# A factorization machine on one core: table of the dense layers moved to the end of the stream, rows at multiples of 512 bytes, sums' product after the first layer

## Chip, core and metric

One core of a Trainium2 chip runs one launch of the kernel. The metric is the device time of that launch in microseconds, as the median of several runs. All inputs lie in the chip's memory (DRAM) and are brought into the on-chip buffer (SBUF) by DMA; the output of 512 numbers is written back by DMA.

## What is computed

A batch of 512 samples with 12,500 inputs each (25.6 MB in float32) goes through a linear term, the pair term of a factorization machine with 16 factors, and a small dense network on the 16 embedded values:

```python
x_reg = input_data @ W_lin.T + b_lin
emb = input_data @ factors
sum_squared = jnp.square(emb.sum(axis=1))
squared_sum = (jnp.square(input_data) @ jnp.square(factors)).sum(axis=1)
h = jax.nn.relu(emb @ W1.T + b1)
h = jax.nn.relu(h @ W2.T + b2)
dnn_out = h @ W3.T + b3
x = x_reg + 0.5 * (sum_squared - squared_sum)[:, None] + dnn_out
x = 0.5 + jax.nn.sigmoid(x) * 5.0
```

W1 is 128x16, W2 is 64x128, W3 is 1x64.

## The kernel before

The input is transposed ahead of the launch, so that one *chunk* is 128 inputs (on the 128 partitions) by 512 samples. There are 98 chunks. With each chunk go 17 columns of weights (`W = 17`: 16 factors and the linear weight).

**What is loaded, and in which order.** SyncE (the SP queue) issues every load, in one order. (1) `first` (L162): a table `par` of 272 columns (204 columns of constants of the dense layers and of the sums, then 68 weight columns of the four chunks `ends`), then the weights and the samples of two chunks: 1364 columns, 5456 bytes in each partition. (2) 23 *groups* of four chunks (L168): each is a row of 2116 columns, 8464 bytes in each partition, 68 weight columns first and 2048 columns of samples behind them. They go into a ring of four slots in the tile `xw` (`slot_row`), which lie one behind the other behind `par`; group n uses slot n mod 4. In DRAM the rows also lie one behind the other. A load into a slot waits until the group that was there has been multiplied and squared (L165 to L167). (3) Four single chunks `ends` into the tile `xe` (L170), 2048 bytes in each partition.

**The loop** (six laps of four slots). For group n ScalarE squares columns 0 to 1279 of the samples (L191) and VectorE columns 1280 to 2047 (L238), after VectorE has squared the factors (L211) and summed them (L236). Both wait for the group's load, and for the slot of the squares to be free, which it is three groups ahead. TensorE, at step n, multiplies the squares of group n-1 (`square_products`) and then the samples of group n (`emb_products`), both into the PSUM tile `emb`. A float32 product shows as two matmuls in the trace, so that four products are x8.

**The end.** TensorE multiplies the four `xe` chunks as they land (`end_products`). The squares of the chunks `ends` are handled apart: ScalarE squares chunks 1 and 2 into `sqe`, VectorE forms `part` out of chunks 0 and 1 and later `sqe` 3. The last `end_products(3)` releases ScalarE, which copies `emb` to SBUF in four quarters (L198). On TensorE's queue there then stand, in this order: the row product of `part` into `fin` (its weights are a column of ones out of `par`), the row product of `sqe` 2 with `ge`, the first dense layer for quarters 0, 1 and 2, the product that sums the embedding (`sums`, L266), the first layer for quarter 3, the second layer for all quarters, and the remaining row products into `fin`. VectorE (quarters 0, 1) and ScalarE (2, 3) apply the first ReLU (L253, L201), ScalarE the second (L204), VectorE turns `sums` into the squared sum (`line` L256, `s2` L259). The row product of `h2_sb` closes `fin`; ScalarE's sigmoid, VectorE's scaling `y` and the store follow.

Of the kernel before, what the change touches and what calls it, by code (L numbers as in the profile page):

```python
# [7 lines left out]
ALU = mybir.AluOpType  # L8
# [3 lines left out]
P = 128  # L12
B = 512
# [15 lines left out]
XW = GROUP * B  # L29
ROW = GW + XW  # L30
RING = 4
# [22 lines left out]
C_ONE = C_PAIR + TILES  # L54
C_END = C_ONE + 1
C_ALL = C_END + ENDS * W
FIRST = C_ALL + GW + HEAD * B

ONE_LIN, ONE = 30, 31


def build(nc, first, groups, ends, out):
    with ExitStack() as ctx:
        def sb(name, shape, dt=F32):
            return ctx.enter_context(nc.sbuf_tensor(name, shape, dt))
# [4 lines left out]
        def sem(name):  # L70
            return ctx.enter_context(nc.semaphore(name))


        xw = sb("xw", [P, C_ALL + RING * ROW])
        xe = sb("xe", [P, ENDS, B])
# [3 lines left out]
        part = sb("part", [P, 2, B])  # L79
        fsqe = sb("fsqe", [P, ENDS, E])  # L80
        ge = sb("ge", [P, ENDS])
# [4 lines left out]
        par = xw[:, 0:C_ALL]  # L86
# [17 lines left out]

        loaded = [sem(f"loaded{r}") for r in range(RING)]
        end_loaded = [sem(f"end_loaded{t}") for t in range(ENDS)]
        pick_cleared = sem("pick_cleared")
# [27 lines left out]
        def slot_row(r, a, b):  # L135
            return xw[:, C_ALL + r * ROW + a:C_ALL + r * ROW + b]

        def factors(row):
            return row.rearrange("p (c k) -> p c k", k=W)[:, :, 0:E]

        def samples(r, a, b):
            return slot_row(r, GW + a, GW + b)

        def quarter(q):
            return slice(q * BLOCK, (q + 1) * BLOCK)
# [14 lines left out]
        @block.sync  # L160
        def _(sp):
            sp.dma_start(xw[:, 0:FIRST], first).then_inc(loaded[0], 16)  # L162
            for n in range(1, GROUPS):
                if n >= RING:
                    sp.wait_ge(embedded, n - RING + 1)  # L165
                    sp.wait_ge(act_squared, n - RING + 2)
                    sp.wait_ge(dve_squared, n - RING + 2)  # L167
                sp.dma_start(slot_row(n % RING, 0, ROW), groups[n - 1]).then_inc(loaded[n % RING], 16)  # L168
            for t in range(ENDS):
                sp.dma_start(xe[:, t, :], ends[t]).then_inc(end_loaded[t], 16)  # L170
            sp.wait_ge(y_done, 1)
            sp.dma_start(out.rearrange("(q b) -> q b", b=BLOCK), y[::QUAD, :]).then_inc(stored, 16)
            sp.wait_ge(stored, 16)

        @block.gpsimd
        def _(pool):
            nc.gpsimd.memset(samples(0, HEAD * B, XW), 0.0).then_inc(rest_zeroed, 1)  # L177
            nc.gpsimd.memset(gz[:, EARLY, :], 0.0).then_inc(g_done, 1)
            nc.gpsimd.memset(gz[:, 0:EARLY, :], 0.0).then_inc(squares_used, EARLY)
            nc.gpsimd.memset(sq[:, RING - 1, SHARE:XW], 0.0).then_inc(dve_squared, 1)  # L180

        @block.scalar
        def _(act):
            nc.scalar.activation(warm[:, :], nc.const_aps.tensor(0.0, (P, 1), F32), ACT.Sigmoid)  # L184
            act.wait_ge(rest_zeroed, 1)
            act.wait_ge(act_squared, 1)
            with act.Fori(0, LAPS) as lap:
                for r in range(RING):
                    act.wait_ge(loaded[r], (lap + 1) * 16)
                    act.wait_ge(squares_used, lap * RING + r + 1)  # L190
                    nc.scalar.activation(sq[:, r, 0:SHARE], samples(r, 0, SHARE), ACT.Square).then_inc(act_squared, 1)  # L191

            for t in (1, 2):
                act.wait_ge(end_loaded[t], 16)
                nc.scalar.activation(sqe[:, t, :], xe[:, t, :], ACT.Square).then_inc(end_squared, 1)  # L195
# [12 lines left out]
        @block.vector
        def _(dve):
            def factor_squares(dst, f):  # L210
                return nc.vector.scalar_tensor_tensor(out=dst, in0=f, scalar=-0.5, in1=f, op0=ALU.mult, op1=ALU.mult)  # L211
# [8 lines left out]
            dve.wait_ge(loaded[0], 16)  # L220
            factor_squares(fsqe[:, :, :], factors(par[:, C_END:C_ALL])).then_inc(end_fsq, 1)
            dve.wait_ge(end_fsq, 1)
            nc.vector.tensor_reduce(ge[:, :], fsqe[:, :, :], AX_X, ALU.add).then_inc(end_g, 1)

# [3 lines left out]
            with dve.Fori(0, LAPS) as lap:  # L228
                for r in range(RING):
                    dve.wait_ge(loaded[r], (lap + 1) * 16)  # L230
                    dve.wait_ge(squares_used, lap * RING + r + 1)  # L231
                    slot = fsq[:, r, :].rearrange("p (c k) -> p c k", k=E)
                    factor_squares(slot, factors(slot_row(r, 0, GW))).then_inc(fsq_done, 1)
# [30 lines left out]
        def _(pe):  # L264
            def add(acc, weights, data):
                return nc.tensor.matmul(acc, weights, data, start=False, stop=True, skip_group_check=True)  # L266
# [6 lines left out]
            def emb_products(r):  # L273
                for c in range(GROUP):
                    last = add(emb[QUAD * c:QUAD * c + W, :], slot_row(r, c * W, (c + 1) * W),
                               samples(r, c * B, (c + 1) * B))
                return last
# [17 lines left out]
            def by_quarters(acc, width, weights, data):  # L295

                for q in range(TILES):
                    last = add(acc[QUAD * q:QUAD * q + width, quarter(q)], weights, data[:, quarter(q)])
                return last

            def end_products(t):
                pe.wait_ge(end_loaded[t], 16)
                return by_quarters(emb, W, par[:, C_END + t * W:C_END + (t + 1) * W], xe[:, t, :])
# [46 lines left out]
            for q in range(TILES):  # L350
# [54 lines left out]
```

## Time and profile before

| | us |
|---|---|
| median of 3 runs (lowest, highest) | 75.09 (74.73, 75.14) |
| the profiled execution's own time | 75.06 |
| its span from the first to the last instruction | 73.3 |

| engine | busy us | share of the span |
|---|---|---|
| PE (TensorE) | 58.4 | 80% |
| DVE (VectorE) | 37.4 | 51% |
| ACT (ScalarE) | 35.4 | 48% |
| DMA queue of SyncE | 26.67 MB | 88.3% of 16 DMA engines' span |

The granted TensorE clock has a mean of 0.999. Matmuls are pipelined, so that PE's busy time counts overlapping work and waiting in the array. In the text, starts and durations are in us from the span's start; a group of instructions that overlap each other is one row, whose duration goes from the first start to the last end.

### The profile page before, as it was taken

What the parts mean: (1) busy time and instruction counts of PE and PEld (TensorE: products, weight loads), DVE (VectorE), ACT (ScalarE), POOL (GpSimd) and SP (SyncE); (2) the same over time, 40 slices, a digit from 0 to 9 for tenths busy, and PEclk for the clock granted to TensorE, in tenths of its full rate; (3) what the DMA queues carried; (4) which work ended last, traced back from release to release, by engine and by line L of the source; (5) the groups of instructions that cost most, each with busy time, mean ns of one, the idle gap of its engine ahead of it and who ended that gap; (6) DMA issues with size and microseconds to landing.
All of it is one profiled execution on the core that took longest, in us unless ns stands there. A gap on an engine that the chain in (4) does not pass through costs nothing.

```text
span 73.3 us, 1411 instructions
## 1 busy us (share of the span) xinstructions
PE 58.4 (80%) x523; PEld 11.0 (15%) x523; DVE 37.4 (51%) x87; ACT 35.4 (48%) x37; POOL 2.1 (3%) x8
## 2 busy tenths in 40 slices
PE   0799997798779779777977977797797789799950
PEld 0211111101001110100101010010101001035810
DVE  4645743753573375357337535733753573489610
ACT  5251642662463265256336525633652563396630
POOL 7400000000000000000000000000000000000000
PEclk9999999999999999999999999999999999999999
DMA  1999999999999999999999999999999999980000
GB/s 15 349 401 411 416 430 430 425 416 430 425 407 430 425 416 416 430 425 411 421 430 407 430 425 411 425 425 416 416 430 425 411 425 430 374 342 18 0 0 1
DMA packets 4041, 26.69 MB, mean 364 GB/s; under 512 B 452, under 2 KB 456, under 8 KB 1096
## 3 DMA queue, kind: packets, MB, share of 16 engines
q1 hardware_dynamic: 4040, 26.67, 88.3%
q8 instruction: 1, 0.02, 0.1%
HBM read 26.66 MB, written 0.00 MB: 364 GB/s over the span
## 4 chain that ended last, share of the span: by engine, by line
DMA 36%; PE 32%; DVE 25%; issue 3%; ACT 0%; DVEq 0%; SPq 0%
DMA xw<-groups 36%; PE emb L266 27%; DVE sq L238 15%; DVE fsq L211 4%; DVE gz L236 3%; PE fin L266 2%; DVE sq L218 2%; PE h L317 1%; DVE ones L215 1%; PE emb L317 1%; ACT sig L206 0%; DVE zeros L213 0%; DVE y L261 0%; PE sums L266 0%; DVEq L231 0%
## 5 line engine op out<-in xcount | busy, mean ns | idle before, releaser
L191 ACT ACTIVATE sq<-xw 128x1280 f32<-128x1280 f32 x24 | 30.5, 1271 | 32.8 <-PE emb L266 28.7
L266 PE MATMUL emb<-sq,gz 128*18 128x512 f32 x200 | 28.0, 631 | 10.3 <-DVE sq L238 9.7
L266 PE MATMUL emb<-xw 128*17 128x512 f32 x192 | 26.1, 617 | 0.1
L238 DVE TENSOR_TENSOR sq<-xw 128x768 f32<-128x768 f32 x24 | 22.8, 949 | 0.0
L211 DVE SCALAR_TENSOR_TENSOR fsq<-xw 128x64 f32<-128x64 f32 x24 | 5.4, 226 | 28.4 <-PE emb L266 27.2
L266 PEld LDWEIGHTS emb<-sq,gz 128*18 128x18 f32 x200 | 4.1, 97 | 31.9 <-ACT sq L191 30.7
L266 PEld LDWEIGHTS emb<-xw 128*17 128x17 f32 x192 | 3.5, 97 | 23.1 <-DMA xw<-groups 21.1
L236 DVE TENSOR_REDUCE gz<-fsq 128x4 f32<-128x64 f32 x24 | 5.3, 222 | 0.8
L270 PE MATMUL sums<-zeros 32*128 32x128 bf16 x1 | 0.3, 282 | 1.8 <-DVE pick L217 1.8
L184 ACT ACT_TABLE_LOAD x1 | 1.3, 1283 | 0.7 <-PEq L399 0.7
L266 PE MATMUL emb<-xe,xw 128*17 128x128 f32 x32 | 1.4, 274 | 0.0
L317 PE MATMUL h<-emb_sb,xw 128*32 128x128 f32 x32 | 1.2, 272 | 0.0
L218 DVE MEMSET sq<- 128x1280 f32 x1 | 1.1, 1125 | 0.2 <-issue 0.2
L195 ACT ACTIVATE sqe<-xe 128x512 f32<-128x512 f32 x2 | 1.2, 623 | 0.0
L266 PEld LDWEIGHTS emb<-xe,xw 128*17 128x17 f32 x32 | 0.8, 96 | 1.5 <-DMA xe<-ends 1.0
L198 ACT COPY emb_sb<-emb 128x128 f32<-128x128 f32 x4 | 0.8, 281 | 0.6 <-PE emb L266 0.6
L261 DVE TENSOR_SCALAR y<-sig 128x128 f32<-128x128 f32 x1 | 0.2, 227 | 1.5 <-ACT sig L206 1.5
L177 POOL MEMSET xw<- 128x1024 f32 x1 | 1.0, 951 | 0.3 <-POOLq L399 0.3
L211 DVE SCALAR_TENSOR_TENSOR fsqe<-xw 128x64 f32<-128x64 f32 x1 | 0.2, 226 | 1.4 <-DMA xw<-first 1.4
L201 ACT ACTIVATE h_sb<-h 128x128 f32<-128x128 f32 x2 | 0.6, 278 | 0.7 <-PE h L317 0.7
L317 PEld LDWEIGHTS h<-emb_sb,xw 128*32 128x32 f32 x32 | 0.9, 109 | 0.1
L241 DVE SCALAR_TENSOR_TENSOR part<-sqe,ge,part 128x512 f32<-128x512 f32 x1 | 0.8, 752 | 0.1
(42 smaller groups left out, 13.7 us busy)
## 6 DMA issues: line engine op xcount, KB each, us to landing
xw<-groups SPq DMA_DIRECT2D x23, 1058.0 KB, 8.8
xe<-ends SPq DMA_DIRECT2D x4, 256.0 KB, 9.2
xw<-first SPq DMA_DIRECT2D x1, 682.0 KB, 3.7
out<-y SPq DMA_DIRECT2D x1, 2.0 KB
```

The source lines that it names most:

```text
L177: nc.gpsimd.memset(samples(0, HEAD * B, XW), 0.0).then_inc(rest_zeroed, 1)
L184: nc.scalar.activation(warm[:, :], nc.const_aps.tensor(0.0, (P, 1), F32), ACT.Sigmoid)
L191: nc.scalar.activation(sq[:, r, 0:SHARE], samples(r, 0, SHARE), ACT.Square).then_inc(act_squared, 1)
L195: nc.scalar.activation(sqe[:, t, :], xe[:, t, :], ACT.Square).then_inc(end_squared, 1)
L198: nc.scalar.copy(emb_sb[:, quarter(q)], emb[:, quarter(q)]).then_inc(emb_copied[q], 1)
L211: return nc.vector.scalar_tensor_tensor(out=dst, in0=f, scalar=-0.5, in1=f, op0=ALU.mult, op1=ALU.mult)
L218: nc.vector.memset(sq[:, RING - 1, 0:SHARE], 0.0).then_inc(act_squared, 1)
L236: nc.vector.tensor_reduce(sums_at, slot, AX_X, ALU.add).then_inc(g_done, 1)
L238: nc.vector.tensor_tensor(sq[:, r, SHARE:XW], x, x, ALU.mult).then_inc(dve_squared, 1)
L241: return nc.vector.scalar_tensor_tensor(out=out, in0=a, scalar=ge[:, t:t + 1], in1=b, op0=ALU.mult, op1=op)
L266: return nc.tensor.matmul(acc, weights, data, start=False, stop=True, skip_group_check=True)
L317: last = nc.tensor.matmul(acc[first + u:first + u + QUAD, 0:BLOCK], par[:, weights + u:weights + u + QUAD], data, start=True, stop=True)
```

## The change

Three things are done at once.

1. `first` loses the 204 columns of constants: it holds the samples of its two chunks, their weights and the weights of the `ends` chunks, 1160 columns. The constants become an input of their own, `params`, which is loaded into a tile of its own (`par`, 816 bytes in each partition) after the four `ends`. ScalarE waits for it before the second ReLU, VectorE before `line`, and TensorE before the row product of `part`.
2. A group's row holds the samples first and the weights behind them. In DRAM each row takes 2176 columns (8704 bytes, 17 times 512), of which 2116 are loaded; slots in SBUF have the same stride, and small tiles are moved ahead of `xw`. Slot 0 is now the last of the ring in SBUF.
3. TensorE multiplies `sqe` 2 ahead of `part`, and the product for `sums` stands after the first layer of all four quarters.

```diff
-ROW = GW + XW
+ROW = XW + GW
+STRIDE = -(-ROW // P) * P
...
-FIRST = C_ALL + GW + HEAD * B
+FIRST = HEAD * B + GW + ENDS * W
+END_W = (RING - 1) * STRIDE + ROW
+SPACE = -(-(END_W + ENDS * W) // P) * P
...
-        xw = sb("xw", [P, C_ALL + RING * ROW])
+        fsqe = sb("fsqe", [P, ENDS, E])
+        ge = sb("ge", [P, QUAD])
+        xw = sb("xw", [P, SPACE])
...
         def slot_row(r, a, b):
-            return xw[:, C_ALL + r * ROW + a:C_ALL + r * ROW + b]
+            at = (r - 1) % RING * STRIDE
+            return xw[:, at + a:at + b]
...
-                sp.dma_start(slot_row(n % RING, 0, ROW), groups[n - 1]).then_inc(loaded[n % RING], 16)
+                sp.dma_start(slot_row(n % RING, 0, ROW), groups[n - 1, :, 0:ROW]).then_inc(loaded[n % RING], 16)
             for t in range(ENDS):
                 sp.dma_start(xe[:, t, :], ends[t]).then_inc(end_loaded[t], 16)
+            sp.dma_start(par[:, :], params).then_inc(par_loaded, 16)
...
+            act.wait_ge(par_loaded, 16)
             for k in (0, 1):
                 act.wait_ge(h2_done, 2 * k + 2)
...
+            dve.wait_ge(par_loaded, 16)
             dve.wait_ge(sums_done, 1)
...
-            pe.wait_ge(ends_added, 1)
-            row_product(fin, lambda q: par[:, C_ONE:C_ONE + 1], quarters(part[:, 1, :]))
             pe.wait_ge(end_g, 1)
             pe.wait_ge(end_squared, 2)
             row_product(fin, lambda q: ge[:, 2:3], quarters(sqe[:, 2, :]))
-            first_layer(0)
-            first_layer(1)
-            first_layer(2)
-            pe.wait_ge(emb_copied[3], 1)
+            pe.wait_ge(par_loaded, 16)
+            pe.wait_ge(ends_added, 1)
+            row_product(fin, lambda q: par[:, C_ONE:C_ONE + 1], quarters(part[:, 1, :]))
+            for q in range(TILES):
+                first_layer(q)
             row_product(sums, lambda q: par[:, C_SUMS:C_SUMS + 2], quarters(emb_sb), 2).then_inc(sums_done, 1)
-            first_layer(3)
             for q in range(TILES):
                 second_layer(q)
```

## Rows read from the trace of the kernel before

**Rows 1.** Page, part 2: DMA busy tenths and GB/s in 40 slices of the span.
```profile
DMA  1999999999999999999999999999999999980000
GB/s 15 349 401 411 416 430 430 425 416 430 425 407 430 425 416 416 430 425 411 421 430 407 430 425 411 425 425 416 416 430 425 411 425 430 374 342 18 0 0 1
```

**Rows 2.** Timeline of DVE: start, us, instruction, idle before it; groups 1, 5 and 23.
```profile
7.65 0.23 DVE L211 SCALAR_TENSOR_TENSOR fsq<-xw 128x64 f32<-128x64 f32 x1 [1.16 <-DMA xw<-groups]
...
17.93 0.22 DVE L211 SCALAR_TENSOR_TENSOR fsq<-xw 128x64 f32<-128x64 f32 x1 [1.22 <-PE emb L266]
...
64.27 0.23 DVE L211 SCALAR_TENSOR_TENSOR fsq<-xw 128x64 f32<-128x64 f32 x1 [1.23 <-PE emb L266]
```

**Rows 3.** Stretches of the stream: busy time by engine, then PEclk, DMA share, GB/s.
```profile
core 0: us, PE busy (x) PEld busy (x) DVE busy (x) ACT busy (x) POOL busy (x), PEclk, DMA share, GB/s
6.24:8.78 2.54, 2.54 (x20) 0.43 (x16) 1.34 (x4) 1.16 (x1) 0.00 (x0) 1.00 1.01 420
...
13.96:16.50 2.54, 2.11 (x16) 0.30 (x16) 1.27 (x4) 1.24 (x2) 0.00 (x0) 1.00 1.02 427
16.50:26.79 10.29, 8.41 (x64) 1.18 (x64) 5.24 (x13) 5.08 (x5) 0.00 (x0) 1.00 1.01 421
...
47.38:57.67 10.29, 8.43 (x64) 1.18 (x64) 5.24 (x13) 5.08 (x5) 0.00 (x0) 1.00 1.01 421
...
63.52:65.46 1.94, 1.93 (x26) 0.37 (x18) 1.15 (x3) 1.20 (x2) 0.00 (x0) 1.00 1.04 400
```

**Rows 4.** DMA issues by line: count, KB each, median us from issue to landing.
```profile
xw<-first SPq DMA_DIRECT2D x1, 682.0 KB, 3.7
```

**Rows 5.** Instructions of the tile xe: its DMA issues and their landing.
```profile
L170 SPq DMA_DIRECT2D xe<-ends x4: 424/430/432, 55.8 to 57.2; - x4
...
DMA to landing us min/median/max: 9.0/9.2/9.4
```

**Rows 6.** Timeline of PEld from 64 us: the first two xe chunks, and part.
```profile
64.83 0.37 PEld L266 LDWEIGHTS emb<-xe,xw 128*17 128x17 f32 x8 [0.49 <-DMA xe<-ends]
65.45 0.13 PEld L266 LDWEIGHTS emb<-xe,xw 128*17 128x17 f32 x8 [0.25 <-DMA xe<-ends]
...
67.20 0.11 PEld L266 LDWEIGHTS fin<-part,xw 128*1 128x1 f32 x8 [0.27 <-DVE part L241]
```

**Rows 7.** Timeline of PE after the stream.
```profile
67.20 0.40 PE L266 MATMUL fin<-part,xw 128*1 128x128 f32 x8
67.42 0.40 PE L266 MATMUL fin<-sqe,ge 128*1 128x128 f32 x8
67.64 0.84 PE L317 MATMUL h<-emb_sb,xw 128*32 128x128 f32 x24
68.29 0.40 PE L266 MATMUL sums<-emb_sb,xw 128*2 128x128 f32 x8
68.51 0.40 PE L317 MATMUL h<-emb_sb,xw 128*32 128x128 f32 x8
...
70.19 0.40 PE L266 MATMUL fin<-h_sb,xw 128*1 128x128 f32 x8
```

**Rows 8.** Timeline of ACT after the stream.
```profile
67.27 0.77 ACT L198 COPY emb_sb<-emb 128x128 f32<-128x128 f32 x4 [0.59 <-PE emb L266]
...
68.98 0.28 ACT L201 ACTIVATE h_sb<-h 128x128 f32<-128x128 f32 x1 [0.16 <-PE h L317]
...
69.77 0.37 ACT L204 ACTIVATE h_sb<-emb,xw 128x128 f32<-128x128 f32 x1 [0.18 <-PE emb L317]
```

**Rows 9.** Timeline of DVE after the stream.
```profile
66.39 0.75 DVE L241 SCALAR_TENSOR_TENSOR part<-sqe,ge,part 128x512 f32<-128x512 f32 x1
...
68.76 0.41 DVE L256 TENSOR_SCALAR line<-sums,xw 128x128 f32<-128x128 f32 x1
69.21 0.29 DVE L259 TENSOR_TENSOR s<-sums,line 128x128 f32<-128x128 f32 x1
```

More of the change, by code:

```diff
@@ L54, with build @@
 C_ONE = C_PAIR + TILES
-C_END = C_ONE + 1
-C_ALL = C_END + ENDS * W
-FIRST = C_ALL + GW + HEAD * B
+C_ALL = C_ONE + 1
+FIRST = HEAD * B + GW + ENDS * W
+END_W = (RING - 1) * STRIDE + ROW
+SPACE = -(-(END_W + ENDS * W) // P) * P
 ONE_LIN, ONE = 30, 31
-def build(nc, first, groups, ends, out):
+def build(nc, first, groups, ends, params, out):
     with ExitStack() as ctx:
@@ L79, in build @@
         part = sb("part", [P, 2, B])
-        fsqe = sb("fsqe", [P, ENDS, E])
-        ge = sb("ge", [P, ENDS])
         sq = sb("sq", [P, RING, XW])
@@ L85, in build @@
         gz = sb("gz", [P, RING, GROUP * ROWS])
-        par = xw[:, 0:C_ALL]
         pick = sb("pick", [1, P], BF16)
@@ L90, in build @@
         warm = sb("warm", [P, 1])
+        par = sb("par", [P, C_ALL])
         emb_sb = sb("emb_sb", [P, B])
@@ L105, in build @@
         loaded = [sem(f"loaded{r}") for r in range(RING)]
+        par_loaded = sem("par_loaded")
         end_loaded = [sem(f"end_loaded{t}") for t in range(ENDS)]
@@ L141, in samples @@
         def samples(r, a, b):
-            return slot_row(r, GW + a, GW + b)
+            return slot_row(r, a, b)
+        end_weights = xw[:, END_W:END_W + ENDS * W]
         def quarter(q):
@@ L161, in _ @@
         def _(sp):
-            sp.dma_start(xw[:, 0:FIRST], first).then_inc(loaded[0], 16)
+            sp.dma_start(xw[:, END_W + ENDS * W - FIRST:END_W + ENDS * W], first).then_inc(loaded[0], 16)
             for n in range(1, GROUPS):
@@ L176, in _ @@
         def _(pool):
-            nc.gpsimd.memset(samples(0, HEAD * B, XW), 0.0).then_inc(rest_zeroed, 1)
+            nc.gpsimd.memset(samples(0, 0, XW - HEAD * B), 0.0).then_inc(rest_zeroed, 1)
             nc.gpsimd.memset(gz[:, EARLY, :], 0.0).then_inc(g_done, 1)
@@ L220, in _ @@
             dve.wait_ge(loaded[0], 16)
-            factor_squares(fsqe[:, :, :], factors(par[:, C_END:C_ALL])).then_inc(end_fsq, 1)
+            factor_squares(fsqe[:, :, :], factors(end_weights)).then_inc(end_fsq, 1)
             dve.wait_ge(end_fsq, 1)
-            nc.vector.tensor_reduce(ge[:, :], fsqe[:, :, :], AX_X, ALU.add).then_inc(end_g, 1)
+            nc.vector.tensor_reduce(ge[:, 0:ENDS], fsqe[:, :, :], AX_X, ALU.add).then_inc(end_g, 1)
             dve.wait_ge(rest_zeroed, 1)
@@ L232, in _ @@
                     slot = fsq[:, r, :].rearrange("p (c k) -> p c k", k=E)
-                    factor_squares(slot, factors(slot_row(r, 0, GW))).then_inc(fsq_done, 1)
+                    factor_squares(slot, factors(slot_row(r, XW, ROW))).then_inc(fsq_done, 1)
                     dve.wait_ge(fsq_done, lap * RING + r + 1)
@@ L274, in emb_products @@
                 for c in range(GROUP):
-                    last = add(emb[QUAD * c:QUAD * c + W, :], slot_row(r, c * W, (c + 1) * W),
+                    last = add(emb[QUAD * c:QUAD * c + W, :], slot_row(r, XW + c * W, XW + (c + 1) * W),
                                samples(r, c * B, (c + 1) * B))
@@ L302, in end_products @@
                 pe.wait_ge(end_loaded[t], 16)
-                return by_quarters(emb, W, par[:, C_END + t * W:C_END + (t + 1) * W], xe[:, t, :])
+                return by_quarters(emb, W, end_weights[:, t * W:(t + 1) * W], xe[:, t, :])
             def row_product(acc, weights, data, width=1):
@@ L371 @@
     full = looped + ENDS * P
-    groups = np.concatenate([
-        weights[:looped].reshape(GROUPS - 1, GROUP, P, W).transpose(0, 2, 1, 3).reshape(GROUPS - 1, P, GW),
-        xt[:looped].reshape(GROUPS - 1, GROUP, P, B).transpose(0, 2, 1, 3).reshape(GROUPS - 1, P, XW)], axis=2)
+    groups = np.zeros((GROUPS - 1, P, STRIDE), np.float32)
+    groups[:, :, 0:XW] = xt[:looped].reshape(GROUPS - 1, GROUP, P, B).transpose(0, 2, 1, 3).reshape(GROUPS - 1, P, XW)
+    groups[:, :, XW:ROW] = weights[:looped].reshape(GROUPS - 1, GROUP, P, W).transpose(0, 2, 1, 3).reshape(GROUPS - 1, P, GW)
@@ L375 @@
     ends = np.ascontiguousarray(xt[looped:full]).reshape(ENDS, P, B)
     first = np.zeros((P, FIRST), np.float32)
+    first[:, FIRST - ENDS * W:FIRST] = weights[looped:full].reshape(ENDS, P, W).transpose(1, 0, 2).reshape(P, ENDS * W)
+    params = np.zeros((P, C_ALL), np.float32)
     for q in range(0, P, QUAD):
-        first[q:q + E, C_W1:C_W1 + H1] = np.asarray(L0_rec_W1).T
-        first[q:q + E, C_SUMS] = 1
-        first[q + E:q + ROWS, C_SUMS + 1] = 1
-        first[q, C_A] = 0.5
-        first[q + 1, C_B] = 1
@@ L384 @@
-        first[q:q + 2, C_PAIR + q // QUAD] = 1
-    first[ONE, C_W1:C_W1 + H1] = np.asarray(L0_rec_b1)
-    first[:, C_W2:C_W2 + H2] = np.asarray(L0_rec_W2).T
-    for h in range(2):
-        first[h * H2:(h + 1) * H2, C_W3 + h] = np.asarray(L0_rec_W3)[0]
-        first[h * H2:(h + 1) * H2, C_B2] = np.asarray(L0_rec_b2)
-    first[ONE_LIN, C_SUMS + 1] = np.asarray(L0_rec_b_lin)[0]
-    first[ONE, C_SUMS + 1] = np.asarray(L0_rec_b3)[0]
-    first[:, C_ONE] = 1
-    first[:, C_END:C_ALL] = weights[looped:full].reshape(ENDS, P, W).transpose(1, 0, 2).reshape(P, ENDS * W)
+        params[q:q + E, C_W1:C_W1 + H1] = np.asarray(L0_rec_W1).T
@@ new lines @@
+        params[q:q + E, C_SUMS] = 1
+        params[q + E:q + ROWS, C_SUMS + 1] = 1
+        params[q, C_A] = 0.5
+        params[q + 1, C_B] = 1
+        params[q:q + 2, C_PAIR + q // QUAD] = 1
+    params[ONE, C_W1:C_W1 + H1] = np.asarray(L0_rec_b1)
+    params[:, C_W2:C_W2 + H2] = np.asarray(L0_rec_W2).T
+    for h in range(2):
+        params[h * H2:(h + 1) * H2, C_W3 + h] = np.asarray(L0_rec_W3)[0]
+        params[h * H2:(h + 1) * H2, C_B2] = np.asarray(L0_rec_b2)
+    params[ONE_LIN, C_SUMS + 1] = np.asarray(L0_rec_b_lin)[0]
@@ L394 @@
+    params[ONE, C_SUMS + 1] = np.asarray(L0_rec_b3)[0]
+    params[:, C_ONE] = 1
     for c in range(HEAD):
         x, w = xt[full + c * P:full + (c + 1) * P], weights[full + c * P:full + (c + 1) * P]
-        first[:len(x), C_ALL + c * W:C_ALL + (c + 1) * W] = w
-        first[:len(x), C_ALL + GW + c * B:C_ALL + GW + (c + 1) * B] = x
+        at = HEAD * B + (GROUP - HEAD + c) * W
+        first[:len(x), c * B:(c + 1) * B] = x
+        first[:len(x), at:at + W] = w
     nc = bacc.Bacc("TRN2", target_bir_lowering=False, num_devices=1)
-    arrays = {"first": first, "groups": groups, "ends": ends}
+    arrays = {"first": first, "groups": groups, "ends": ends, "params": params}
```

## The prediction, made before the changed kernel was run

> **What bounds the kernel now.** I read the page's slices first. The 16 DMA engines are busy in nine tenths or more from the second slice to the 35th, at 401 to 430 GB/s [rows 1]; the last five slices hold hardly any transfer. So there are two stages: a stream of some 63 us and a tail of dependent small work.
>
> Next, who sets the pace of the stream? The timeline shows VectorE beginning group 1 at 7.65 and group 23 at 64.27 [rows 2]: (64.27 - 7.65) / 22 = 2.574 us for a group. Most of these rows name TensorE as releaser. That is a coincidence of time: by the code L211 waits for the load and for `squares_used`, and the latter is three groups ahead. A group is 128 x 8464 bytes = 1.0834 MB, and 1.0834 MB in 2.574 us is 421 GB/s, just what the stretches of the stream show from 16.50 to 57.67, at a DMA share of 1.01 [rows 3]. The transfers are the bound. The engines follow: in a stretch of four groups (10.29 us) VectorE is busy 5.24, ScalarE 5.08 and TensorE 8.4 by a measure that counts overlap [rows 3].
>
> The third view is the timeline of the tail. After the last chunk TensorE, ScalarE and VectorE hand each other quarters, and the end is set by a chain: first layer of quarter 3 (68.51), its ReLU on ScalarE (68.98), second layer, second ReLU (69.77), closing product (70.19) [rows 7, 8]. What comes behind it (sigmoid, `y`, store) is not touched.
>
> **Part 1, the table of constants leaves `first`.** 204 columns are 816 bytes in each of 128 partitions, 104 KB. At the stream's 421 GB/s [rows 3] that is 0.25 us by which `first`, and so everything queued behind it, lands earlier. Nothing else hides there: the transfers are the bound from the first one on. Gain 0.25.
>
> The table comes back behind `ends`, where it must land before TensorE asks for it. The last `xe` chunk is issued at 57.2 and lands at most 9.4 later, at 66.6 [rows 5]. The table is issued directly behind it, 9 us ahead of its use, so its issue (0.43 us) costs nothing. Its transfer, at the 400 GB/s at which the 2048-byte rows run [rows 3], takes 0.26 us; its rows are shorter, so I allow twice that. It lands at 66.9 to 67.1 in the old frame of time. TensorE asks for it after `sqe` 2, for `part`, at about 67.2: `part` itself ends at 66.39 + 0.75 = 67.14 [rows 9]. Cost nothing; the cover is the last two `end_products` and the row product of `sqe` 2. When the cover is gone, everything on TensorE's queue waits, the whole first layer with it. The waits put on ScalarE and VectorE come later still and stand where those engines idle.
>
> A rule speaks against this part. The Trainium skill's "SBUF — State Buffer", section on the DMA setup-cost knee, has every transfer pay a roughly fixed 2 us that doesn't scale with bytes, and advises one large transfer over several. By that fit the table would take an estimated 2.24 us. Here two `xe` chunks reach TensorE at 64.83 and 65.45 [rows 6], 0.62 us apart for 256 KB, so that a transfer queued behind another shows no such fixed part. What it would do if it held is a rival below.
>
> **Part 2, rows at multiples of 512 bytes.** Instructions and bytes stay the same: 23 loads of 128 rows of 8464 bytes. What may change is the pace of a row. An 8464-byte row is 16 x 512 + 272, so in DRAM every row now starts at another remainder, and every slot in SBUF too. The trace has two hints on what that costs.
>
> First, the engines can take these very rows faster. In the stretch 13.96 to 16.50 they read 427 GB/s, in all later ones 421 [rows 3]. Yet VectorE's starts were already 2.57 us apart ((17.93 - 7.65) / 4) [rows 2]: the landings never ran at the 427 pace, which is 2.537 us for a group. I read this as reads that first run ahead and are then held back by slower writes into SBUF.
>
> Second, the `xe` chunks, whose rows start at multiples of 512 bytes in DRAM and lie in one block with a row of 2048 bytes, land every 0.62 us [rows 6], which is 423 GB/s, though they have four times as many rows for a byte and are read at 400 [rows 3]. So aligned rows land faster than they are read, and unaligned ones more slowly than they can be read. With all rows aligned the reads should set the pace, at 427.
>
> The gain would be 22 intervals x (2.574 - 2.537) = 0.81 us. The bounds: best is the page's best recurring slice, 430 GB/s [rows 1], 2.520 us for a group, 22 x 0.054 = 1.2 us. Worst is a loss: the slowest full stretch, 420 [rows 3], is 2.580 us, 22 x 0.006 = 0.13 us. I take 0.81, since a stretch of the same rows shows it and the `xe` rows name a reason. Compute has the room: ScalarE and VectorE are under 55% busy, and TensorE's squares of group n, which now end about when group n+1 lands, would end some 0.04 us after it, which delays nothing that adds up.
>
> The Trainium skill's "DMA: Bandwidth & Descriptors", section on how a descriptor splits into AXI transactions, says that a descriptor that starts off a 256-byte boundary fetches the bytes below its start as well. For a mean start of 120 bytes that is an estimated 1.4% of a row and would give about the same gain, but it would have held the 13.96 to 16.50 stretch at 421 too, and the row says 427; so I rest the term on the rows.
>
> **Part 3, the order in the tail** (old frame of time, without the shifts above). A row product or a quarter of the first layer takes 0.22 us of TensorE's queue (67.20 to 67.42 to 67.64; 24 matmuls from 67.64 to 68.29) and ends 0.40 after its start [rows 7]. TensorE idled 0.27 until 67.20 for `part` [rows 6]. `sqe` 2 now goes into that gap, at about 67.0, and `part` at 67.22. The first layer then waits for ScalarE's first copy: 67.27 + 0.28 = 67.55 (a copy is taken as long as the ReLU of the same shape) [rows 8], so it begins at about 67.6 instead of 67.64; its four quarters end their issue at 68.48, and quarter 3 begins at 68.26 instead of 68.51. That moves its ReLU from 68.98 to 68.73, the second ReLU from 69.77 to 69.52, and the closing product from 70.19 to 69.94: 0.25 us.
>
> What is late next is the squared sum. `sums` moves from 68.29 to 68.48, hence `line` from 68.76 to 68.95 and the end of `s2` from 69.50 to 69.69 [rows 9]. The row product of `s2` needs a start of 0.05 and an issue of 0.22, so the closing product can't start before 69.96. Gain 70.19 - 69.97 = 0.22. The bounds: 0.25 where `s2` is a little earlier; nothing where TensorE takes the interleaved products as slowly as today.
>
> **Sum.** 0.25 + 0.81 + 0.22 = 1.28 us. From the profiled execution's 75.06 that gives 73.8. This execution lies within the runs shown (74.73 to 75.14, median 75.09). About 0.5% (0.4 us) is what a measurement here can tell from no change.
>
> **Rivals.**
> Alignment does nothing (the change doesn't do what it says in its second part). For it: the 427 stretch had unaligned rows, and a state of the memory may explain both paces. Then only 0.25 + 0.22 remain: 74.6, with the loss bound and no tail gain up to 74.9. Chance 0.2.
> The table comes late (slower). A transfer that finds the queue empty pays more: `first`, 682 KB, needs 3.7 us from issue to landing [rows 4], where 421 GB/s would need 1.66, so 2.0 us over. If the table paid this behind `ends`, it would land 2.3 us after the last chunk, at 68.9 in the old frame instead of 66.9; `part` would start at 68.95 and the first layer at 69.2 instead of 67.6, 1.6 us late: 73.8 + 1.6 = 75.4. This begins to cost once the table lands over 0.3 us later than I have it, and makes the kernel slower than before from 1.6. Against it: 0.62 us between queued chunks. Chance 0.05.
> The aligned rows collide: rows that all start at the same remainder could meet at one bank or port and run slower than today. The kernel loses from 2.595 us for a group on (22 x 0.021 eats 0.47). Nothing in the trace shows it, and the `xe` rows speak against it. At 2.61 it would be 75.06 - 0.47 + 22 x 0.036 = 75.4. Chance 0.04.
> More than I have: reads get faster as well, 430 GB/s or above: 73.4. Chance 0.08.
>
> **How the numbers follow.** The forecast, alignment at or near the 427 pace, has the remaining 0.63: 73.8, from 73.5 to 74.2 by partial gains. The range goes from the best bound (73.4) to the no-alignment case at 74.7; outside lie the slower rivals (0.09), the upper end of the no-alignment case (0.06) and some 0.04 below. Faster by over 0.5% (under 74.7): 0.63 + 0.08 + two thirds of the 0.2 = 0.84. Within: 0.08. Slower: the two slower rivals, some of it within, 0.08.
>
> **What would show it.** Part 1: `first` at 580 KB lands 0.25 earlier; `part` and the first layer wait for copies or `part`, not for the table's DMA. Part 2: VectorE's L211 starts 2.54 apart in the whole stream, and the stretches at 427 GB/s; 2.57 and 421 would refute it. Part 3: the first layer's four quarters run without `sums` among them, ScalarE's ReLU of quarter 3 directly behind that of quarter 2, and `s2` ends just before the closing product; if the closing product waits for `s2` long, the gain shrinks. The prediction is wrong if the pace of a group doesn't move, or if a wait on the table's DMA heads the tail.

## The result and the profile after

| | before | after |
|---|---|---|
| median us (lowest, highest) | 75.07 (74.73, 75.14) | 74.43 (74.36, 74.53) |
| profiled execution, its span | 75.06, 73.3 | 74.40, 72.6 |

The ratio is 0.9926, interval [0.9907, 0.9946]: 0.64 us faster, where 1.28 was forecast. The time lies in the range, but near its end, at the case "alignment does nothing".

The timeline of the changed kernel shows where the gain is and where it is not. VectorE's L221 is the old L211; groups 1, 3 and 23, then the tail:

```profile
6.96 0.23 DVE L221 SCALAR_TENSOR_TENSOR fsq<-xw 128x64 f32<-128x64 f32 x1 [0.72 <-DMA xw<-groups]
...
12.20 0.22 DVE L221 SCALAR_TENSOR_TENSOR fsq<-xw 128x64 f32<-128x64 f32 x1 [1.24 <-PE emb L277]
...
63.77 0.23 DVE L221 SCALAR_TENSOR_TENSOR fsq<-xw 128x64 f32<-128x64 f32 x1 [1.24 <-PE emb L277]
...
66.51 0.42 PE L277 MATMUL fin<-sqe,ge 128*1 128x128 f32 x8
...
66.79 0.40 PE L277 MATMUL fin<-part,par 128*1 128x128 f32 x8
67.08 0.81 PEld L328 LDWEIGHTS h<-emb_sb,par 128*32 128x32 f32 x32 [0.19 <-ACT emb_sb L207]
67.08 1.08 PE L328 MATMUL h<-emb_sb,par 128*32 128x128 f32 x32
...
67.98 0.40 PE L277 MATMUL sums<-emb_sb,par 128*2 128x128 f32 x8
68.02 0.50 ACT L210 ACTIVATE h_sb<-h 128x128 f32<-128x128 f32 x2 [0.47 <-PE h L328]
...
68.53 0.41 DVE L267 TENSOR_SCALAR line<-sums,par 128x128 f32<-128x128 f32 x1 [0.43 <-PE sums L277]
...
69.02 0.37 ACT L214 ACTIVATE h_sb<-emb,par 128x128 f32<-128x128 f32 x1
69.31 0.11 PEld L277 LDWEIGHTS fin<-s,par 128*1 128x1 f32 x8 [0.42 <-DVE s L270]
69.31 0.40 PE L277 MATMUL fin<-s,par 128*1 128x128 f32 x8
...
69.53 0.40 PE L277 MATMUL fin<-h_sb,par 128*1 128x128 f32 x8
```

Group 3 of the kernel before:

```profile
12.79 0.23 DVE L211 SCALAR_TENSOR_TENSOR fsq<-xw 128x64 f32<-128x64 f32 x1 [1.24 <-PE emb L266]
```

- **Start:** group 1 begins at 6.96 instead of 7.65 [rows 2], 0.69 earlier; 0.25 was worked out.
- **Pace:** (63.77 - 12.20) / 20 = 2.579 us for a group. Before: (64.27 - 12.79) / 20 = 2.574, with group 23 from [rows 2]. Forecast was 2.537. Group 23 is only 0.50 earlier, at 63.77.
- **Tail:** from group 23 to the closing product 69.53 - 63.77 = 5.76, before 70.19 - 64.27 = 5.92 [rows 2, 7]: 0.16 gained of 0.22.

The 0.50 by which group 23 starts earlier and the 0.16 of the tail make up the 0.66 between the two profiled executions. The stretches of the stream say the same as the pace, 420 GB/s where the forecast wanted 427 (columns as in [rows 3]):

```profile
16.50:26.79 10.29, 8.40 (x68) 1.18 (x64) 5.25 (x12) 5.08 (x4) 0.00 (x0) 1.00 1.01 420
...
47.38:57.67 10.29, 8.38 (x68) 1.18 (x64) 5.24 (x12) 5.08 (x4) 0.00 (x0) 1.00 1.01 420
```

Part 6 of the changed kernel's page (issue, KB, us to landing) has the table land as long after its issue as the chunks ahead of it:

```profile
xe<-ends SPq DMA_DIRECT2D x4, 256.0 KB, 9.3
xw<-first SPq DMA_DIRECT2D x1, 580.0 KB, 3.5
par<-params SPq DMA_DIRECT2D x1, 102.0 KB, 9.3
```

### The profile page after: what moved, and what is told of

Its sections match the earlier page's. It is cut to its first block, busy times and chain, and to the rows that moved or that the text cites. A ratio compares the mean times of both kernels' runs of the same rounds, so it can differ in the third digit from the quotient of the medians.

```text
span 72.6 us, 1415 instructions
## 1 busy us (share of the span) xinstructions
PE 57.4 (79%) x523; PEld 11.0 (15%) x523; DVE 37.4 (51%) x87; ACT 35.3 (49%) x37; POOL 2.1 (3%) x8
## 4 chain that ended last, share of the span: by engine, by line
DMA 59%; DVE 17%; PE 17%; issue 2%; ACT 0%; DVEq 0%; SPq 0%
DMA xw<-groups 59%; PE emb L277 14%; DVE sq L248 8%; DVE fsq L221 2%; DVE gz L246 2%; PE fin L277 2%; DVE sq L228 2%; PE h L328 1%; DVE ones L225 1%; DVE line L267 1%; DVE s L270 0%; ACT sig L216 0%; DVE zeros L223 0%; PE sums L277 0%; DVE y L272 0%
## 5 line engine op out<-in xcount | busy, mean ns | idle before, releaser
L277 PE MATMUL emb<-sq,gz 128*18 128x512 f32 x200 | 27.2, 614 | 10.3 <-DVE sq L248 9.7
L221 DVE SCALAR_TENSOR_TENSOR fsq<-xw 128x64 f32<-128x64 f32 x24 | 5.4, 225 | 28.1 <-PE emb L277 25.9
L328 PE MATMUL h<-emb_sb,par 128*32 128x128 f32 x32 | 1.1, 276 | 0.0
L328 PEld LDWEIGHTS h<-emb_sb,par 128*32 128x32 f32 x32 | 0.8, 109 | 0.2 <-ACT emb_sb L207 0.2
L221 DVE SCALAR_TENSOR_TENSOR fsqe<-xw 128x64 f32<-128x64 f32 x1 | 0.2, 226 | 1.1 <-DMA xw<-first 1.1
L251 DVE SCALAR_TENSOR_TENSOR sqe<-xe,ge 128x512 f32<-128x512 f32 x1 | 0.7, 747 | 0.0
```

The costliest lines, as they stand in the source:

```text
L251: return nc.vector.scalar_tensor_tensor(out=out, in0=a, scalar=ge[:, t:t + 1], in1=b, op0=ALU.mult, op1=op)
L328: last = nc.tensor.matmul(acc[first + u:first + u + QUAD, 0:BLOCK], par[:, weights + u:weights + u + QUAD], data, start=True, stop=True)
```

## The experiments

In all of them *pace* is the time between VectorE's starts (L211 of the kernel before) of groups 3 and 23, over 20.

**One part at a time.** First the table alone, rows and order as before (TensorE waits for the table where it takes `part` first):

```diff
-FIRST = C_ALL + GW + HEAD * B
+EW = ENDS * W
+FIRST = EW + GW + HEAD * B
...
+            sp.dma_start(par[:, :], params).then_inc(par_loaded, 16)
```

> Only the table moves behind the ends; rows and order stay. Theory N (alignment is worth nothing): first lands 0.25 us earlier, group 23 too, the order of the tail costs as before: 74.8 us. Theory S (the changed kernel's further 0.3 us at the start comes from the shorter first transfer, whose start leaves the DMA engines less apart): group 3 begins on VectorE at about 12.2, 74.5 us. VectorE's pace stays at 2.574 in both.

74.55 us, before 74.98, ratio 0.9946 [0.9929, 0.9962]. Group 1 at 7.08, group 3 at 12.19, pace (63.49 - 12.19) / 20 = 2.565. The larger gain at the start belongs to the table's move. In the old order the table is late by a little (timeline of PEld):

```profile
66.48 0.13 PEld L270 LDWEIGHTS fin<-part,par 128*1 128x1 f32 x8 [0.18 <-DMA par<-params]
```

Then the alignment alone, the table still in `first` (behind the weights of `ends`), the old order:

```diff
+FIRST = HEAD * B + GW + ENDS * W + C_ALL
...
+        par = xw[:, PAR:PAR + C_ALL]
```

> Only the rows and tiles move to multiples of 512 bytes; the table stays in first, the order stays. Theory N: pace of a group 2.574 to 2.579, no gain: 75.1 us. Theory A (alignment helps only at the start, where single packets are slow): group 3 begins on VectorE at about 12.45, 74.8 us. The forecast's step (pace 2.537) would give 74.3.

74.89 us, ratio 0.999 [0.9979, 1.0001]. Group 1 at 7.62, pace (64.34 - 12.77) / 20 = 2.579. The alignment alone gives nothing that is clear of the noise, neither at the start nor in the stream.

Then the order alone:

```diff
-            pe.wait_ge(ends_added, 1)
-            row_product(fin, lambda q: par[:, C_ONE:C_ONE + 1], quarters(part[:, 1, :]))
...
+            for q in range(TILES):
+                first_layer(q)
             row_product(sums, ...)
-            first_layer(3)
```

> Only TensorE's order in the tail changes; the table is there from the start. The working of the forecast gives 0.22 us: 74.85. If the wait for the squared sum that the changed kernel shows is what limits, 0.16 to 0.2: 74.9. If the order gives nothing by itself: 75.1.

74.76 us, ratio 0.9968 [0.9956, 0.998], so 0.22 us with 0.15 to 0.33 as the interval. Its timeline:

```profile
68.47 0.40 PE L266 MATMUL sums<-emb_sb,xw 128*2 128x128 f32 x8
...
69.73 0.40 PE L266 MATMUL fin<-s,xw 128*1 128x128 f32 x8
69.95 0.40 PE L266 MATMUL fin<-h_sb,xw 128*1 128x128 f32 x8
```

And VectorE's in the same kernel:

```profile
68.94 0.41 DVE L256 TENSOR_SCALAR line<-sums,xw 128x128 f32<-128x128 f32 x1 [0.37 <-PE sums L266]
```

`line` starts 0.07 after `sums` ends (68.47 + 0.40 = 68.87). In the changed kernel it starts 0.15 after (67.98 + 0.40 = 68.38, `line` 68.53). The squared sum is the last to arrive in both, so these 0.08 account for the 0.06 that the tail lacks. The kernel with the table alone has the same 0.14 (`sums` from 67.65, `line` at 68.19). On VectorE's way such kernels differ from the order alone in two things: the separate wait for the table, and the tile from which `line` reads its constants. Which of them costs the time wasn't tried apart.

Last, everything but the alignment (table last and new order, both diffs above):

> The changed kernel without its alignment: table last, new order, rows as before. Theory N: 0.25 + 0.2 less than before, 74.6 to 74.65; with S another 0.3 less: 74.3, no slower than the changed kernel. Theory A: the start of the changed kernel is lost, 74.65. The step of the forecast would have it 0.8 us slower than the changed kernel.

74.43 us, ratio 0.9924 [0.9907, 0.994], pace (63.70 - 12.40) / 20 = 2.565: without the aligned rows, and as fast as the changed kernel. Part by part the two differ. This kernel begins group 3 later (12.40 against 12.20), its stream is faster (2.565 against 2.579), and its tail is slower, 69.62 - 63.70 = 5.92 against 5.76. In the tail it is the `xe` chunks that come later, 0.68 us apart on PEld's timeline:

```profile
64.31 0.30 PEld L270 LDWEIGHTS emb<-xe,xw 128*17 128x17 f32 x8 [0.55 <-DMA xe<-ends]
64.99 0.13 PEld L270 LDWEIGHTS emb<-xe,xw 128*17 128x17 f32 x8 [0.37 <-DMA xe<-ends]
65.67 0.11 PEld L270 LDWEIGHTS emb<-xe,xw 128*17 128x17 f32 x4 [0.33 <-DMA xe<-ends]
```

The first two are 0.62 apart before [rows 6] and in the changed kernel (64.33 and 64.95). This comes back below.

**What holds the pace at 2.58?** All four start from the changed kernel and have one run each. First, few squares (from the second lap on ScalarE and VectorE leave most of them out):

```diff
+            for start, stop, cols in ((0, 1, SHARE), (1, LAPS, 8)):
+                with act.Fori(start, stop) as lap:
...
+                        nc.scalar.activation(sq[:, r, 0:cols], samples(r, 0, cols), ACT.Square).then_inc(act_squared, 1)
```

> The changed kernel, in which ScalarE and VectorE square only 8 columns each from the second lap on (the rest of the squares is left out). Theory C (the engines' traffic in SBUF slows the writes of the transfers): the landings come faster than 2.578 us from group 4 on, towards 2.54. Theory B (a ceiling of the transfer path itself, about 422 GB/s): pace stays at 2.578 and the time within 0.2 us of the changed kernel's.

74.30 us. ScalarE's work falls from 5.08 to 0.84 us and VectorE's from 5.24 to 2.08 in a stretch of 10.29, and the transfers stay where they were (a stretch, columns as in [rows 3]):

```profile
16.50:26.79 10.29, 7.61 (x65) 1.57 (x64) 2.08 (x12) 0.84 (x4) 0.00 (x0) 1.00 1.02 421
```

Pace (63.67 - 12.00) / 20 = 2.584. Traffic of ScalarE and VectorE is not the cause.

Second, the same rows of DRAM for every group (the other groups' inputs are left out):

```diff
-                sp.dma_start(slot_row(n % RING, 0, ROW), groups[n - 1, :, 0:ROW]).then_inc(loaded[n % RING], 16)
+                sp.dma_start(slot_row(n % RING, 0, ROW), groups[0, :, 0:ROW]).then_inc(loaded[n % RING], 16)
```

> The changed kernel, in which every group is loaded from the rows of the first one (the other inputs are left out). Theory M (reading ever new addresses of the memory sets the pace): landings faster than 2.578. Theory B: pace stays at 2.578.

74.39 us, pace (63.77 - 12.20) / 20 = 2.579. New addresses in DRAM are not the cause.

Third, the padding is loaded too (`end_weights` moves behind it):

```diff
-                sp.dma_start(slot_row(n % RING, 0, ROW), groups[n - 1, :, 0:ROW]).then_inc(loaded[n % RING], 16)
+                sp.dma_start(slot_row(n % RING, 0, STRIDE), groups[n - 1]).then_inc(loaded[n % RING], 16)
```

> The changed kernel, loading each row's padding as well: 8704 bytes, whole multiples of 512 in length too. Theory B (bytes alone): the pace grows as the bytes, 2.578 x 8704 / 8464 = 2.651 us. Theory L (the length that is no multiple of 512 costs, the start does not): less than that, down to 2.60.

75.18 us. Groups 3 and 23:

```profile
12.48 0.23 DVE L221 SCALAR_TENSOR_TENSOR fsq<-xw 128x64 f32<-128x64 f32 x1 [1.30 <-DMA xw<-groups]
...
64.55 0.22 DVE L221 SCALAR_TENSOR_TENSOR fsq<-xw 128x64 f32<-128x64 f32 x1 [1.30 <-DMA xw<-groups]
```

The pace is 2.604, not 2.651: 2.8% more bytes cost 1.0% more time, and 128 x 8704 bytes in 2.604 us are 428 GB/s. This was the first sight of the forecast's fast pace, and it came from the length.

Fourth, starts at odd multiples of 4 bytes:

```diff
-STRIDE = -(-ROW // P) * P
+STRIDE = -(-ROW // P) * P + 1
...
-            at = (r - 1) % RING * STRIDE
+            at = 1 + (r - 1) % RING * STRIDE
```

> The changed kernel with rows that start at odd multiples of 4 bytes: stride of 2177 columns in DRAM and SBUF, all slots one column further. If the start of a row matters anywhere below 512 bytes, it is slower than both kernels (2.60 us or more for a group). Theory B: 2.574 to 2.579 as in both.

74.42 us, pace (63.75 - 12.17) / 20 = 2.579, exactly as with aligned starts.

**Which length?** A little padding in each row, the starts aligned (`LOAD = 2120`, then 2128 columns, and 2148 further down):

```diff
-                sp.dma_start(slot_row(n % RING, 0, ROW), groups[n - 1, :, 0:ROW]).then_inc(loaded[n % RING], 16)
+                sp.dma_start(slot_row(n % RING, 0, LOAD), groups[n - 1, :, 0:LOAD]).then_inc(loaded[n % RING], 16)
```

> The changed kernel, each group's row loaded with 4 more columns: 8480 bytes, a whole multiple of 32 but not of 64. If what slows the rows is a length that breaks off inside a unit of 32 bytes, the row costs as the 8704-byte rows do for a byte: 1.0854 MB at 428 GB/s, 2.537 us for a group, and 74.43 - 22 x 0.04 = 73.5 us, or 73.7 if the last chunks give some back. If the unit is 64 bytes or more, or if only bytes count: pace 2.58 to 2.59, 74.5 us.

> The same with 12 more columns: 8512 bytes, a multiple of 64, not of 128. Unit of 32 or 64 bytes: 2.546 us for a group, 73.7 to 73.9 us. Unit of 512 bytes or bytes alone: 2.59, 74.7 us.

8480 bytes: 74.48 us, pace 2.579 (12.28 to 63.86). 8512 bytes: 74.53 us, 2.579 (12.39 to 63.97). Both theories of a unit of 32 or 64 bytes fall, and so does a price by bytes: 48 bytes more in a row cost nothing.

The same length with the rows one behind the other (`ROW = GW + XW + 4` in the kernel with everything but the alignment), and with odd starts (`LOAD` in the kernel of the odd starts):

> No alignment at all (table last, new order, rows one behind the other as before), but 4 columns of padding in each row: 8480 bytes. If the length is the cause and the start is not: 2.537 us for a group, no slower than the changed kernel with the same length (73.5 to 73.7). If the length counts only together with an aligned start: 2.57, 74.4 us.

> Rows of 8480 bytes that start at odd multiples of 4 bytes. Length alone: 2.537 as with the aligned start. If a row must start and end on the unit: 2.58.

Rows one behind the other: 75.07 us, ratio 1.001 [0.9996, 1.0023], slower than without the 16 bytes. Odd starts: 74.74 us in its one run, two long intervals early on (2.83 and 2.64 us) and 2.579 after them ((64.13 - 17.70) / 18). VectorE's timeline of the rows one behind the other has a pattern (groups 14, 15, 16, 18 and 19):

```profile
40.98 0.23 DVE L214 SCALAR_TENSOR_TENSOR fsq<-xw 128x64 f32<-128x64 f32 x1 [1.25 <-PE emb L270]
...
43.60 0.22 DVE L214 SCALAR_TENSOR_TENSOR fsq<-xw 128x64 f32<-128x64 f32 x1 [1.28 <-PE emb L270]
...
46.17 0.23 DVE L214 SCALAR_TENSOR_TENSOR fsq<-xw 128x64 f32<-128x64 f32 x1 [1.23 <-PE emb L270]
...
51.32 0.23 DVE L214 SCALAR_TENSOR_TENSOR fsq<-xw 128x64 f32<-128x64 f32 x1 [1.24 <-PE emb L270]
...
53.95 0.23 DVE L214 SCALAR_TENSOR_TENSOR fsq<-xw 128x64 f32<-128x64 f32 x1 [1.28 <-PE emb L270]
```

Every fourth group, always that of slot 3, comes 2.62 to 2.65 after the one before, the others 2.55 to 2.60. Over groups 3 to 23 that is (64.31 - 12.56) / 20 = 2.588, where the same kernel without the 16 bytes has 2.565 and aligned rows of this length have 2.579. So the place of a row does count, for some places and lengths; whether its place in DRAM or in SBUF, these runs don't tell. Nor does the pattern: the 8448-byte rows below, whose slots all start alike, have it too, 2.57 to 2.59 for slot 3 and 2.47 to 2.48 for slot 1. My next guess was a price by blocks: SBUF is cut into blocks of a fixed size, and a row pays in full for each block that it touches.

**Across the step of 16 units.** All weights of the 23 groups come in one transfer behind `first`, with rows of 2048 columns, and in a second kernel with 4 columns of padding (`ROW = 2052`). Rows and slots lie one behind the other here, so that the padded ones also start 16 bytes further on from slot to slot. Both kernels need an unrolled loop, whose own price the third one measures:

```diff
-ROW = XW + GW
+ROW = 2048
...
+            sp.dma_start(wall[:, :], all_weights).then_inc(w_loaded, 16)
...
-            with pe.Fori(0, LAPS) as lap:
+            for lap in range(LAPS):
```

> The changed kernel with rows of exactly 8192 bytes: the weights of the 23 groups come in one transfer of 6256 bytes a partition behind first, the loop is unrolled. Theory U (a row is paid in started units of 512 bytes, with the reads' own price per row as the other limit): 16 units, a group 2.45 us; 23 x 0.126 less, some 1.9 for the weights more: 73.4 us. Theory B (bytes at 422 GB/s): 2.485 us for a group and 74.4 us, as the bytes are the same in all.

> The same with 16 bytes of padding in each row: 8208 bytes. Theory U: 17 units again, 2.578 us for a group, 0.13 us above the 8192-byte rows, 76.3 us. Theory B: 2.49 us, 0.1 us in all above them.

> The changed kernel with its three loops unrolled, nothing else. If the form of the loop is free: pace 2.578, 74.4 us. If the longer instruction streams are fetched through the same DMA engines at a price: up to some tenths of a microsecond more.

8192 bytes: 74.87 us; 8208 bytes: 77.1 (76.73, 77.10 and 77.62, and one execution of 80.50); the third, the control, 75.77, 1.3 above the changed kernel. VectorE's timeline of the 8192-byte rows over four undisturbed groups:

```profile
49.57 0.23 DVE L230 SCALAR_TENSOR_TENSOR fsq<-wall 128x64 f32<-128x64 f32 x1 [1.46 <-DMA xw<-groups]
...
59.29 0.23 DVE L230 SCALAR_TENSOR_TENSOR fsq<-wall 128x64 f32<-128x64 f32 x1 [1.08 <-DMA xw<-groups]
```

And that of the 8208-byte rows over eight:

```profile
28.98 0.23 DVE L230 SCALAR_TENSOR_TENSOR fsq<-wall 128x64 f32<-128x64 f32 x1 [2.21 <-DMA xw<-groups]
...
48.97 0.23 DVE L230 SCALAR_TENSOR_TENSOR fsq<-wall 128x64 f32<-128x64 f32 x1 [1.15 <-DMA xw<-groups]
```

9.72 / 4 = 2.430 and 19.99 / 8 = 2.499: 16 bytes, with the starts that shift with them, cost 0.07 us, where their share of the row would be 0.005. A price by bytes alone is out; but a unit of 512 bytes is out too, for 8208 bytes would then cost the 2.578 of 8464. Units of 256 bytes fit better: 32 for 8192, 33 for 8208, 34 for 8464 to 8512. Only 8704 bytes, 34 units too, are slower, at 2.604. The control's loss is told below.

**The test of the blocks.** A row of 8464 bytes is 33 x 256 + 16. Loading 2112 columns (33 x 256) and bringing the last 4 with `first` takes the overhang away, with the loops as they were. GpSimd copies these 4 columns behind the row, and VectorE and TensorE wait for the copy:

```diff
+LOAD = 2112
...
-                sp.dma_start(slot_row(n % RING, 0, ROW), groups[n - 1, :, 0:ROW]).then_inc(loaded[n % RING], 16)
+                sp.dma_start(slot_row(n % RING, 0, LOAD), groups[n - 1, :, 0:LOAD]).then_inc(loaded[n % RING], 16)
...
+                nc.gpsimd.tensor_copy(slot_row(n % RING, LOAD, ROW), xw[:, at:at + REST]).then_inc(rests, 1)
```

> The changed kernel with rows of 8448 bytes, 33 x 256: the last 4 weight columns of each group come with first (368 bytes a partition more) and GpSimd copies them behind the row. Theory V (a write is paid in the blocks of 256 bytes that it touches in SBUF; 8464 bytes touch 34, 8448 aligned ones 33): 2.528 us for a group, first 0.1 us later, 22 x 0.05 = 1.1 less; with some of it given back by the last chunks 73.4 to 73.7 us. Theory B (bytes): 2.574 us, 74.5 us.

The second kernel shifts its slots by 64 bytes (`at = 16 + (r - 1) % RING * STRIDE`), the third loads 8592 bytes:

> The same, all slots shifted by 64 bytes in SBUF (DRAM as before), so that each row of 8448 bytes touches 34 blocks of 256. Theory V: the gain is lost, 2.578 us for a group, 74.5 us. If only the length counts: as without the shift, 2.528 us.

> The changed kernel with 32 columns of padding loaded: 8592 bytes, still within 34 blocks of 256, but 68 blocks of 128 instead of 67. Blocks of 256: 2.578 us for a group, as for 8464 bytes. Blocks of 128 or less: 2.61.

8448 bytes: **73.58 us**, ratio to before 0.9812 [0.979, 0.9834]. Groups 3 and 23 on VectorE:

```profile
12.34 0.23 DVE L234 SCALAR_TENSOR_TENSOR fsq<-xw 128x64 f32<-128x64 f32 x1 [1.24 <-PE emb L291]
...
62.90 0.23 DVE L234 SCALAR_TENSOR_TENSOR fsq<-xw 128x64 f32<-128x64 f32 x1 [1.23 <-PE emb L291]
```

The pace is 50.56 / 20 = 2.528, as worked out. Shifted by 64 bytes: 74.40 us, ratio 0.9916 [0.9889, 0.9942], and its groups 3 and 23:

```profile
12.44 0.22 DVE L234 SCALAR_TENSOR_TENSOR fsq<-xw 128x64 f32<-128x64 f32 x1 [1.22 <-PE emb L291]
...
63.64 0.22 DVE L234 SCALAR_TENSOR_TENSOR fsq<-xw 128x64 f32<-128x64 f32 x1 [1.23 <-PE emb L291]
```

51.20 / 20 = 2.560: the same bytes, the same DRAM rows, another place in SBUF, and 0.032 us a group are gone (0.050 were expected, so the block count is not the whole of it). In time 0.82 of the 0.85 us between 73.58 and the changed kernel's 74.43 are gone. 8592 bytes: 74.47 us in one run, pace (63.81 - 12.30) / 20 = 2.576: blocks of 256, not of 128.

| bytes in a row | blocks of 256 | pace, us |
|---|---|---|
| 8192 (unrolled) | 32 | 2.430 |
| 8208 (unrolled, starts 16 bytes further on from slot to slot) | 33 | 2.499 |
| 8448 | 33 | 2.528 |
| 8448, shifted by 64 bytes | 34 | 2.560 |
| 8464, 8480, 8512, 8592 | 34 | 2.576 to 2.579 |
| 8704 | 34 | 2.604 |

An estimate from these rows: two limits, of which the slower sets the pace, come near most of the table. One is 2.578 / 34 = 0.0758 us for a block, the other 428 GB/s for the bytes. By blocks 8208 bytes would need 2.50 and 8464 to 8592 bytes 2.578; by bytes 8448 and 8704 would need 2.53 and 2.60. Two rows don't fit: 8192 bytes would need 2.450 by bytes and took 2.430, and the shifted rows 2.578 by blocks and took 2.560. Nor do the limits tell why unaligned rows of 8464 bytes ran at 2.565 to 2.574.

The counts of blocks take it that the aligned slots start on a block. No trace shows where a tile begins in SBUF; that the 8448-byte rows are slower when shifted fits it.

The `xe` chunks are a second sign for blocks in SBUF, with their rows in DRAM as before. Their tile lies behind `xw`, and taking 816 bytes out of `xw` moves it by a distance that is no multiple of 256, so that it can't start on a block both before and in the kernel with everything but the alignment. A row of 2048 bytes touches 8 blocks if it starts on one and 9 if not. At 0.0758 us that is 0.61 and 0.68; 0.62 and 0.68 were measured. The place of 8448-byte rows in DRAM alone wasn't changed in any run.

## Why the prediction went wrong, step by step

**What bounds the kernel** was right: with most of the squares gone the time fell by 0.1 us, and the pace of the rows alone moved it by 0.85.

**Part 2 failed**, 0.81 predicted and no gain measured: alone 74.89 against 74.98 with an interval that takes in no change, and 2.579 us for a group where 2.537 was forecast. That the start gave more than its 0.25, for another reason than the one forecast, made up for a part of the miss; this was luck. Two steps of part 2 were wrong.

The first is the reading that gave the term its size, "the engines can take these very rows faster". It set one stretch of 2.54 us, at 427 GB/s, against stretches of 10.29 us at 421. Cut into stretches of 2.54 us, the stream of the kernel before goes up and down between 410 and 427 from 16.50 on; the highest and one of the lowest (columns as in [rows 3]):

```profile
16.50:19.04 2.54, 2.10 (x16) 0.29 (x16) 1.29 (x4) 1.25 (x2) 0.00 (x0) 1.00 1.03 427
36.82:39.36 2.54, 2.07 (x20) 0.29 (x16) 1.28 (x4) 1.24 (x2) 0.00 (x0) 1.00 0.99 410
```

So 427 was the scatter of a short stretch and no sign of reads that run ahead. That rows of 8448 and 8704 bytes, full blocks, did run at 428 (128 x 8448 bytes / 2.528 us) is luck as far as this reading goes.

The second is the remedy, "with all rows aligned the reads should set the pace". What slows a row is not that its start changes but that its last 16 bytes open another block of 256. 8464 bytes are 33 x 256 + 16, so an aligned row touches 34 blocks, and any other start, short of the last 16 bytes of a block, gives 34 as well: aligning had nothing to save. The step in the pace between 8448 and 8464 bytes is shown; that it lies in SBUF rests on the shifted slots, which lose 0.032 of the 0.050, and on the `xe` chunks. I also misread these chunks. They land at 423 GB/s, the groups at 421 [rows 3, 6], and I made the two points between them a sign of alignment. Their rows are aligned and of full blocks at once, so that they couldn't tell the one from the other.

The Trainium skill's "DMA: Bandwidth & Descriptors", section on how a descriptor splits into AXI transactions, cuts a transfer into transactions of 256 bytes and a leftover of the rest. The table bears the unit of 256 out. By the section's count a leftover of 16 bytes would cost less than one of 144, but here 8464 to 8592 bytes cost the same within 0.003 us; the measurement decides.

**Part 1 was too small.** 0.25 of transfer was worked out, 0.43 [0.28, 0.53] was measured alone, with group 3 0.60 earlier and some given back by the tail. The three kernels with the table in `first` (before, the alignment alone, the order alone) begin group 1 at 7.62 to 7.65, those with the table last and one group behind `first` at 6.83 to 7.35. `first` itself came as worked out, 0.26 earlier; VectorE's first instruction on it, before and in the changed kernel:

```profile
4.48 0.23 DVE L211 SCALAR_TENSOR_TENSOR fsqe<-xw 128x64 f32<-128x64 f32 x1 [1.40 <-DMA xw<-first]
4.22 0.23 DVE L221 SCALAR_TENSOR_TENSOR fsqe<-xw 128x64 f32<-128x64 f32 x1 [1.14 <-DMA xw<-first]
```

The step "Nothing else hides there" failed: the rest, some 0.3 us with the table moved alone, arises between `first` and group 1. The bytes of `first` alone don't explain it, for the kernel with 8448-byte rows has 626 KB there, nearly half way back to 682, and begins group 1 at 7.10. Why is open; it wasn't tried apart. The cover for the table held: in the changed kernel TensorE waits for ScalarE's copy (67.08), not for the table. Had the table paid the fixed 2 us of the Trainium skill's "SBUF — State Buffer", section on the DMA setup-cost knee, on top of its place in the queue, it would have taken that much longer to land than the chunks ahead of it. It took 9.3 us from issue to landing for 102 KB, as they did for 256 KB.

**Part 3 was right alone** (0.22 predicted, 0.22 measured, closing product at 69.95 where 69.96 was the bound) and 0.06 short in the whole. `line`, which the squared sum hangs on, starts 0.08 later after `sums` once the table has a tile and a wait of its own. The prediction costed that wait at nothing on VectorE, where it stands in front of the very instruction that had become the last to arrive; that the wait is what costs the 0.08 is likely, not shown.

**The rivals.** "Alignment does nothing" happened, and was given 0.2. Its reason, a state of the memory, finds no support: the run that reads the same rows keeps the pace, and the 427 that it was to explain was scatter. "The table comes late" shows only in the old order, with 0.18 us. Rows that collide (2.595 us for a group or more) and reads at 430 GB/s didn't show: the changed kernel has 2.579 and 420.

## What to carry to other kernels

When transfers bound a kernel, compare the pace of a load with its bytes at two or three lengths before blaming its alignment: here a row that overhung a block of 256 bytes by 16 paid about as much as for the whole block, on every row of every load, and moving those few bytes was worth more (0.85 us) than the whole change (0.64). An aligned start in SBUF is the condition for that, not the gain. A rate from a short stretch is to be set against other stretches of the same length. And a wait that costs nothing today may stand ahead of the instruction that the same change makes critical.

## What the runs showed of the hardware beyond that

An unrolled loop isn't free for a kernel bound by transfers: the profile counts the fetching of instructions among the packets of the same 16 DMA engines. The control has four packets in the instruction queue q8 where the changed kernel has one; part 3 of the control's page:

```profile
q8 instruction: 4, 0.07, 0.3%
```

Its VectorE timeline has a group that comes 3.89 us after the one before:

```profile
22.31 0.23 DVE L221 SCALAR_TENSOR_TENSOR fsq<-xw 128x64 f32<-128x64 f32 x1 [1.24 <-DMA xw<-groups]
...
26.20 0.23 DVE L221 SCALAR_TENSOR_TENSOR fsq<-xw 128x64 f32<-128x64 f32 x1 [2.54 <-DMA xw<-groups]
```

One of the four packets falls there. From 22 to 24 us the DMA view has:

```profile
q8 instruction: 1, 0.02, 3.4%
```

3.4% of 16 engines' 2 us is 1.09 us of one engine. An estimate from the timeline: 3.89 - 2.58 = 1.31 us lost in that one interval, about the whole 1.34 by which the control is slower. I take it that one engine held up in this way delays the load whose rows it carries, and every load behind it; that is argued from these rows, not shown apart. The kernel with 8192-byte rows is unrolled too, and its weights land ahead of group 1, which begins at 8.80 instead of 6.96; so its better pace doesn't win.
